# A decoder layer: keys and values projected from operands split in two, and the order of the context stage's side work changed

## The diff under test

Weights `wk`, `wv` are split once by VectorE into high and low fp32r parts. The context of a batch is loaded once instead of twice, and VectorE splits it with a cast (slot 1) and a subtract (slot 4); one column of zeros makes it 376 wide. Keys and values are then three fp32r matmuls each. Keys move from slots 0 and 2 to slots 8 and 10, queries from slot 4 to 3, values from slots 6, 8, 10 to 2, 4, 6 and from two to three batches ahead. On SyncE's queue the store of the key parts stands at a batch's begin, the shift row goes ahead of the query store, and the stack loads come last. GpSimd does the residual add and the queries first, then the keys. Forty semaphore increments ahead of TensorE's work are gone.

```diff
PAIRS = B // 2
-LEAD = 40
+SCE = SC + 1
 def attention_phase(nc, m, ctx, io):
...
     idb = sb("idb", [128, 128], BF16)
-    ctxK = sb("ctxK", [C, SC])
-    ctxV = sb("ctxV", [C, SC])
+    wkp = [sb(f"wkp{i}", [C, E], F32R) for i in range(2)]
+    wvp = [sb(f"wvp{i}", [C, E], F32R) for i in range(2)]
+    ctxr = sb("ctxr", [C, SCE])
+    ctxp = [[sb(f"ctxp{j}{i}", [C, SCE], F32R) for i in range(2)] for j in range(2)]
     kf = sb("kf", [128, KE, SC])
...
     def pieces(p, j):
         b = p * 2 + j
-        todo = {0: ("k", b + 4, 0), 2: ("k", b + 4, 1), 4: ("q", p + 2 + j, 1 - j), 6: ("v", b + 2, 0), 8: ("v", b + 2, 1), 10: ("v", b + 2, 2)}
+        todo = {8: ("k", b + 4, 0), 10: ("k", b + 4, 1), 3: ("q", p + 2 + j, 1 - j), 2: ("v", b + 3, 0), 4: ("v", b + 3, 1), 6: ("v", b + 3, 2)}
         if isinstance(p, int) and p == -2 and j == 0:
-            todo[3] = ("q", 0, 0)
+            todo[1] = ("q", 0, 0)
         return {slot: x for slot, x in todo.items() if there(x[1], N if x[0] == "q" else B)}
     def evicted(kind, q, i):
...
         @block.sync
         def _(sp):
-            sp.dma_start(ctxK[:, :], io["ctxT"][:, 0:SC]).then_inc(s["ctxK_in"], 16)
+            sp.wait_ge(s["ctx_clear"], 1)
+            sp.dma_start(ctxr[:, 0:SC], io["ctxT"][:, 0:SC]).then_inc(s["ctx_in"], 16)
             for dst, src in ((wk[:, :], io["Wk"]), (wv[:, :], io["Wv"]), (wq[:, :, :], io["Wq"].rearrange("(k p) n -> p k n", p=128)),
...
                 for j in range(2):
                     b = p * 2 + j
-                    if there(b + 2, B):
-                        after(sp, s["v_ps"], (b + 2) * CHUNKS)
+                    keep_tokens(b - 2, j)
+                    if there(b + 3, B):
+                        sp.wait_ge(s["k3"], (b + 4) * KE)
                         apart(sp, m)
-                        sp.dma_start(ctxV[:, :], io["ctxT"][:, bass.ds((b + 2) * SC, SC)]).then_inc(s["ctxV_in"], 16)
+                        sp.dma_start(kscr[bass.ds(b + 3, 1)].rearrange("a c t p n -> p (a c t) n"), kp[:, :, :, :].rearrange("p c t n -> p (c t) n")).then_inc(s["kscr_in"], 16)
+                    if there(b + 5, B):
+                        sp.wait_ge(s["ctx_low"], b + 5)
+                        apart(sp, m)
+                        sp.dma_start(ctxr[:, 0:SC], io["ctxT"][:, bass.ds((b + 5) * SC, SC)]).then_inc(s["ctx_in"], 16)
+                    shift_row(b + 1, 1 - j, k if j == 0 else nk)
+                    if j == 0 and there(p + 2, N):
+                        sp.wait_ge(s["q3"], p + 3)
+                        apart(sp, m)
+                        sp.dma_start(qscr[bass.ds((p + 2) * 2, 2)].rearrange("b c t p n -> p (b c t) n"), qp[:, :, :, :, :].rearrange("p b c t n -> p (b c t) n")).then_inc(s["qscr_in"], 16)
                     if there(b + 3, B):
...
                         load_stack(b + 3, p + 1 + j, 1 - j, nk if j == 0 else k)
-                    keep_tokens(b - 2, j)
-                    if there(b + 5, B):
-                        sp.wait_ge(s["k_ps"], (b + 5) * KE)
-                        apart(sp, m)
-                        sp.dma_start(ctxK[:, :], io["ctxT"][:, bass.ds((b + 5) * SC, SC)]).then_inc(s["ctxK_in"], 16)
-                    shift_row(b + 1, 1 - j, k if j == 0 else nk)
-                    if there(b + 4, B):
-                        sp.wait_ge(s["k3"], (b + 5) * KE)
-                        apart(sp, m)
-                        sp.dma_start(kscr[bass.ds(b + 4, 1)].rearrange("a c t p n -> p (a c t) n"), kp[:, :, :, :].rearrange("p c t n -> p (c t) n")).then_inc(s["kscr_in"], 16)
-                    if j == 0 and there(p + 2, N):
-                        sp.wait_ge(s["q3"], p + 3)
-                        apart(sp, m)
-                        sp.dma_start(qscr[bass.ds((p + 2) * 2, 2)].rearrange("b c t p n -> p (b c t) n"), qp[:, :, :, :, :].rearrange("p b c t n -> p (b c t) n")).then_inc(s["qscr_in"], 16)
             steps(sp, -2, 2, N - 4, N + 2, step)
...
         def _(pe):
...
             pe.wait_ge(s["ready"], 1)
-            for _ in range(LEAD):
-                apart(pe, m)
-            def project(kind, q, i, prior):
+            pe.wait_ge(s["w_low"], 2)
+            def project(kind, q, i, jq, prior):
                 after(pe, *prior)
                 if kind == "k":
-                    pe.wait_ge(s["ctxK_in"], (q + 1) * 16)
-                    pe.matmul(pj[:, 0:SC], wk[:, i * 128:(i + 1) * 128], ctxK[:, :], start=True, stop=True).then_inc(s["k_ps"], 1)
+                    pe.wait_ge(s["ctx_low"], q + 1)
+                    product(pe, pj[:, 0:SCE], [w[:, i * 128:(i + 1) * 128] for w in wkp], [c[:, :] for c in ctxp[jq]], True, True).then_inc(s["k_ps"], 1)
                 elif kind == "q":
...
                 else:
-                    pe.wait_ge(s["ctxV_in"], (q + 1) * 16)
-                    pe.matmul(pj[:, 0:E], ctxV[:, CHUNK[i]:CHUNK[i] + 128], wv[:, :], start=True, stop=True).then_inc(s["v_ps"], 1)
+                    pe.wait_ge(s["ctx_low"], q + 1)
+                    product(pe, pj[:, 0:E], [c[:, CHUNK[i]:CHUNK[i] + 128] for c in ctxp[jq]], [w[:, :] for w in wvp], True, True).then_inc(s["v_ps"], 1)
             def prior(p, j, slot):
...
                                 after(pe, s["q_sb"], q * 2 + i)
-                            project(kind, q, i, prior(p, j, slot))
+                            project(kind, q, i, 1 - j if kind == "v" else j, prior(p, j, slot))
                         if there(b - 2, B) and slot == 0:
...
         @block.vector
         def _(dve):
+            dve.memset(ctxr[:, SC:SCE], 0.0).then_inc(s["ctx_clear"], 1)
             dve.memset(ones[:, :], 1.0).then_inc(s["ones_done"], 1)
...
             dve.tensor_scalar(bqs[:, :], bq[:, :], DK ** -0.5, None, ALU.mult).then_inc(s["ready"], 1)
+            for w, parts in ((wk, wkp), (wv, wvp)):
+                high(dve, parts[0][:, :], w[:, :]).then_inc(s["w_high"], 1)
+            dve.wait_ge(s["w_high"], 2)
+            for w, parts in ((wk, wkp), (wv, wvp)):
+                dve.tensor_tensor(parts[1][:, :], w[:, :], parts[0][:, :], ALU.subtract).then_inc(s["w_low"], 1)
             dve.memset(pv_bank[:, :], 0.0)
...
             for j in range(2):
...
                 for j in range(2):
...
                     for slot in range(SLOTS):
+                        if slot == 1 and there(b + 4, B):
+                            dve.wait_ge(s["ctx_in"], (b + 5) * 16)
+                            after(dve, s["v_ps"], (b + 3) * CHUNKS)
+                            apart(dve, m)
+                            high(dve, ctxp[j][0][:, :], ctxr[:, :]).then_inc(s["ctx_high"], 1)
+                        if slot == 4 and there(b + 4, B):
+                            dve.wait_ge(s["ctx_high"], b + 5)
+                            apart(dve, m)
+                            dve.tensor_tensor(ctxp[j][1][:, :], ctxr[:, :], ctxp[j][0][:, :], ALU.subtract).then_inc(s["ctx_low"], 1)
                         if there(b - 1, B) and slot == 3:
...
                                 after(act, s["pv_ps"], (q - 3) * SLOTS)
-                                act.activation(V[nk][:, j, i, :, 0:DK], pj[:, 0:E].rearrange("p (h d) -> p h d", h=NH), ACT.Identity, scale=vmask[:, i:i + 1]).then_inc(s["v_sb"], 1)
+                                act.activation(V[nk if j == 0 else k][:, 1 - j, i, :, 0:DK], pj[:, 0:E].rearrange("p (h d) -> p h d", h=NH), ACT.Identity, scale=vmask[:, i:i + 1]).then_inc(s["v_sb"], 1)
             steps(act, -2, 2, N - 4, N + 1, step)
         @block.gpsimd
...
             def step(p, half, k):
                 for j in range(2):
                     b = p * 2 + j
+                    if there(b - 2, B):
+                        pool.wait_ge(s["x2_done"], b - 1)
+                        apart(pool, m)
+                        pool.tensor_tensor(m.xres[:, bass.ds(b - 2, 1), :].rearrange("p a e -> p (a e)"), x2[j][:, :], m.b2_rows[:, :], ALU.add).then_inc(s["x2_kept"], 1)
+                    if j == 0 and there(p + 2, N):
+                        pool.wait_ge(s["q_sb"], (p + 3) * 2)
+                        after(pool, s["qscr_in"], (p + 2) * 16)
+                        apart(pool, m)
+                        high(pool, qp[:, :, 0], qf[:, :, :, :]).then_inc(s["q1"], 1)
+                        pool.wait_ge(s["q1"], p + 3)
+                        pool.tensor_tensor(qr[:, :, :, :], qf[:, :, :, :], qp[:, :, 0], ALU.subtract).then_inc(s["q_rest"], 1)
+                        pool.wait_ge(s["q_rest"], p + 3)
+                        apart(pool, m)
+                        high(pool, qp[:, :, 1], qr[:, :, :, :]).then_inc(s["q2"], 1)
+                        pool.wait_ge(s["q2"], p + 3)
+                        pool.tensor_tensor(qp[:, :, 2], qr[:, :, :, :], qp[:, :, 1], ALU.subtract).then_inc(s["q3"], 1)
                     if there(b + 4, B):
...
                             pool.tensor_tensor(kr[:, t, :], kf[:, t, :], kp[:, 0, t, :], ALU.subtract).then_inc(s["k_rest"], 1)
```

(19 more changed lines are left out.)

## What the kernel has to compute

```python
q = (x @ Wq + bq)            # x: 32 x 112 x 256
k = (ctx @ Wk + bk)          # ctx: 32 x 375 x 128, Wk: 128 x 256
v = (ctx @ Wv + bv)
scores = einsum('bhqd,bhkd->bhqk', q, k) / sqrt(16)
attn = softmax(scores)
out = einsum('bhqk,bhkd->bhqd', attn, v) @ Wo + bo
x = layernorm(x + out)
```

## Where the time went without the edit

| | before |
|---|---|
| time, median of 3 (lowest to highest) | 1156.37 us (1151.95 to 1158.4) |
| profiled execution, its own time | 1155.42 us |
| its span | 1153.5 us |
| TensorE matmul busy (PE) | 957.8 us, 83% |
| TensorE weight load busy (PEld, beside PE) | 757.9 us, 66% |
| VectorE busy (DVE) | 805.3 us, 70% |
| ScalarE busy (ACT) | 576.6 us, 50% |
| GpSimd busy (POOL) | 579.1 us, 50% |

### Its profile

The page is one execution under the profiler, slowest core; times in us unless marked ns, Lnnn a source line. Parts: engine busy times, 40 slices in busy tenths (PEclk is TensorE's granted clock), DMA queues, the critical chain, the costliest instruction groups (busy, mean ns, idle before and its releaser), DMA issues. The chain is left out here.

```text
span 1153.5 us, 27759 instructions
## 1 busy us (share of the span) xinstructions
PE 957.8 (83%) x9176; PEld 757.9 (66%) x9176; DVE 805.3 (70%) x1459; ACT 576.6 (50%) x1172; POOL 579.1 (50%) x679
## 2 busy tenths in 40 slices
PE   3677787788724799999999999999984799999996
PEld 2677777777612466666666666676663588888776
DVE  3689999999642466666666666666753967777775
ACT  1455555555311266667766766667772213332222
POOL 4666667666355555555555555555201533333333
PEclk9799999999955699999999999999996799999999
DMA  4100110100015877777777766777601100000001
GB/s 124 33 25 17 32 32 16 32 24 8 16 43 127 215 172 171 180 182 177 165 183 175 168 175 171 167 176 182 152 4 52 43 5 21 21 20 19 18 19 32
DMA packets 88739, 103.68 MB, mean 90 GB/s; under 512 B 33586, under 2 KB 81780, under 8 KB 85492
## 3 DMA queue, kind: packets, MB, share of 16 engines
q1 hardware_dynamic: 88676, 102.87, 36.1%
HBM read 74.81 MB, written 27.87 MB: 89 GB/s over the span
## 5 line engine op out<-in xcount | busy, mean ns | idle before, releaser
L895 DVE TENSOR_REDUCE nm<-bank 112x1 bf16<-112x375 f32 (+1 forms) x352 | 243.5, 723 | 112.2 <-PE bank L804 112.0
L931 ACT ACTIVATE PT<-bank 128x448 f32<-128x448 f32 x384 | 205.3, 545 | 146.9 <-PE bank L817 144.3
L804 PE MATMUL bank<-KS,QS 126*112 126x375 bf16 x512 | 141.8, 338 | 10.8 <-ACT mT L956 5.2
L817 PEld LDWEIGHTS bank<-QS,KS 127*128 127x128 bf16 x1536 | 109.7, 98 | 59.1 <-ACT PT L931 10.9
L817 PE MATMUL bank<-QS,KS 127*128 127x112 bf16 x1536 | 139.3, 213 | 8.4 <-DMA QS<-mT 5.4
L1313 POOL TENSOR_TENSOR hT<-h,hT 128x448 fp32r<-128x448 f32 x64 | 81.7, 1310 | 128.5 <-DVE hT L123 128.5
L1278 ACT ACTIVATE h<-bank,b 128x448 f32<-128x448 f32 x64 | 40.7, 636 | 123.7 <-PE bank L1153 119.6
L130 PEld LDWEIGHTS bank<-w,hT 128*112 128x112 f32 x768 | 94.5, 177 | 8.5 <-issue 6.0
L130 PE MATMUL bank<-w,hT 128*112 128x256 f32 x768 | 98.9, 285 | 1.4 <-POOL hT L1313 1.4
L782 PE MATMUL bank<-PT,V 128*17 128x112 f32 x3072 | 98.5, 261 | 0.2 <-ACT aT L936 0.2
L1019 POOL TENSOR_TENSOR xres<-x,b_rows 112x256 f32 (+1 forms) x32 | 23.2, 726 | 148.2 <-DVE x L912 148.2
(11 more groups left out here) (161 smaller groups left out, 2032.8 us busy)
## 6 DMA issues: line engine op xcount, KB each, us to landing
k_parts<-kp SPq DMA_DIRECT2D x32, 562.5 KB, 5.0
KS<-k_parts SPq DMA_DIRECT2D x32, 562.5 KB, 5.3
KS<-k_parts SPq DMA_DIRECT2D x32, 375.0 KB, 5.9
ctxK<-in_ctxT SPq DMA_DIRECT2D x32, 187.5 KB, 2.8
KS<-k_parts SPq DMA_DIRECT2D x32, 187.5 KB, 6.0
ctxV<-in_ctxT SPq DMA_DIRECT2D x32, 187.5 KB, 3.9
q_parts<-qp SPq DMA_DIRECT2D x16, 336.0 KB, 4.4
QS<-q_parts SPq DMA_DIRECT2D x32, 168.0 KB, 5.6
```

Source lines behind the costliest of these rows:

```text
L804: mm = pe.matmul(mx_bank[bank_of(g, h - first)][0:S, 0:SC], QS[kk][jj][0:SHIFT_ROW, h, :], KS[kk][jj][0:SHIFT_ROW, h, :], start=True, stop ...
L817: mm = pe.matmul(st_bank[slot % 2][:, i * S:(i + 1) * S], KS[k][j][:, u * 4 + i, CHUNK[c]:CHUNK[c] + 128], QS[k][j][:, u * 4 + i, :], star ...
L895: dve.tensor_reduce(nm[:, first:first + n], src, AX.X, ALU.max, negate=True).then_inc(s["max_done"], 1)
L931: act.activation(PT[(j * SLOTS + slot) % RING][:, :], st_bank[slot % 2][:, 0:W], ACT.Exp).then_inc(s["pt_done"], 1)
```

## Expected

The prediction took TensorE to set the attention stage's pace: 11 us saved by shorter products, minus 4 us and minus 1 us at the begin, gives about 6 us gained, so 1150 us, range 1133 to 1167 us.

## On the chip

The edit hardly moved the run time (+0.45%).

The kernel after takes 1160.62 us (median of 9 runs, 1159.12 to 1163.47) against 1156.37 us: a ratio of 1.0045, 95% interval 1.0028 to 1.0062. It became slower by 4 to 5 us; a gain of 6 us, to 1150 us, was forecast. The profiled execution took 1159.12 us, its span is 1157.3 us.

What follows compares the result with a forecast made beforehand.

Steps and rivals of the forecast that it cites:

- TensorE sets the pace, so only its time counts: Attention stage: TensorE busy 29.35 of 30.3 us in two batches; only its time removed, or waits before it, moves the end.
- Key and value products save 0.35 us a batch, 11 us in all: TensorE, attention loop: three fp32r passes per product save 0.22 us on two keys and 0.12 us on three values per batch.
- the 0.17 us for a pass of 376 columns: TensorE key product: one fp32r pass at full clock, scaled from 0.240 us at 448 columns; three passes 0.51 us.
- the changeovers of 0.12 and 0.07 us: TensorE: time added to the three passes, 0.12 us for a key product (0.51 us) and 0.07 for a value product (0.39).
- VectorE's splitting takes 1 to 2 us a batch and is mostly hidden, as VectorE has 5 us idle: Attention loop: cast and subtract of 128x376 fit VectorE's 5 us idle per batch; its maxima may lag TensorE one group.
- 1 us lost at the begin: Attention stage's begin: first projection waits behind VectorE's memsets, context load no longer behind the stack loads; 1 us lost.
- Waits of 0.1 to 0.2 us a batch: Attention loop: the part of VectorE's added splitting work not hidden returns as waits of 0.1 to 0.2 us a batch.
- the strongest way to the other side: Attention loop: keys in slots 8, 10 and VectorE's operations in 1, 4 delay maxima; TensorE waits 0.6 us a batch, 1165 us.

## Afterwards

### Why the prediction was wrong

A gain of 6 us was forecast, and the kernel became 4 to 5 us slower: inside the stated range of 1133 to 1167 us, but the other way. The main cause of the outcome, a gain that did not come, is that the change loaded slots 1 to 6 of a batch on two engines at once, each close to full, so that the time saved on TensorE turned into waiting. Left as it is, the kernel takes 1160.6 us with a batch every 15.28 us. With only the query projection moved out of ScalarE's way it took 1159.4 us, with only VectorE's splitting moved to where VectorE idled (and the context load moved ahead for it) 1161.3 us, and with both 1152.0 us, a batch every 14.86 us. The kernel before took 1154.8 to 1156.4 us beside them, a batch every 15.22 us. In the two profiled executions, 3.8 us apart, the loop between the third and the twenty-ninth batch accounts for 1.8 us of the loss and the stage's end for 2.7 us, while the begin gained 1.1 us. So the two full engines explain why nothing was gained; most of the small loss on top is the end, whose cause is open.

- *TensorE sets the pace, so only its time counts.* This is the step that failed. It held for the kernel before (29.35 of 30.3 us busy), and it was carried over to the kernel after, where the work of each slot is another. Slots 0 to 6 lost two key products, got two value products and two VectorE operations. TensorE then waited 0.56 us a batch for the bank that ScalarE had not emptied, and its busy time fell to 28.20 us of 30.3 while the pitch went from 15.22 to 15.28 us.
- *Key and value products save 0.35 us a batch, 11 us in all.* The mechanism was right, the size a little high. With the three passes alone in the old order, and no splitting on VectorE, the pitch fell by 0.28 us and the stage by 6.6 us; the whole kernel gained 3.2 us by its medians (1151.7 beside 1154.9). In the kernel after a key product took 0.60 us and a value product 0.47 us, where 0.63 and 0.46 us were forecast. The key product came that near partly by luck: no row shows the 0.17 us for a pass of 376 columns or the changeovers of 0.12 and 0.07 us. Scaling the 256-column pass of 0.129 us gives an estimate of 0.19 us a pass, so three passes fill 0.57 of the 0.60 us.
- *VectorE's splitting takes 1 to 2 us a batch and is mostly hidden, as VectorE has 5 us idle.* The two operations took 0.89 us, less than forecast. But the idle time was counted over the whole batch: 3.0 us of it lie in one gap in slots 7 and 8 of the kernel after, and from the first maximum to the end of slot 6, 7.4 us, VectorE had less than 1 us free. The splitting there costs nothing visible as long as ScalarE holds TensorE up anyway; it holds TensorE up once ScalarE no longer does.
- *1 us lost at the begin.* The begin gained 1.1 us up to the third batch: the first key product moved from 343.7 to 359.7 us behind VectorE's memsets, but the later context loads no longer stood behind the stack loads (before, the keys of the second and third batch waited 6.9 and 7.4 us for theirs). The sign was wrong and the size small.
- *Waits of 0.1 to 0.2 us a batch come back, and the strongest way to the other side has 0.6 us a batch and 1165 us.* That way had the place right on VectorE's side alone. It did not name ScalarE, whose eviction of slot 4's value stands behind logarithm, reciprocal, query and exponent. Against the pitch of 14.94 us that the passes alone reach, 0.34 us a batch came back.
- *Not foreseen: the stage's end.* The last shift row landed 3.3 us after its issue, where the median of the kernel after is 1.7 us; TensorE waited 2.14 us for it (before 0.52 us), and in the 2.5 us behind it the granted clock was 0.50, the lower of its two levels (1.2 GHz), so that four matmuls took 0.56 us instead of 0.37. After waits of 2.20 and 1.90 us in two of the variants the clock stayed at 1.00. The stage's end took 2.7 us more in this execution. In the profiles of the four variants of the new order with three passes the wait was 1.90 to 2.41 us, in the one with f32 products 0.55 us. The queue does not tell them apart: the next issue comes 1.7 us behind the row before and after. Why the row lands late was not tried and is open. It is part of the measured outcome and no part of the 8 to 9 us above, since the variant with both edits has it too.

The page "Perfetto Trace Analysis" of the Trainium skill says under "Optimization Strategies" that where the matmul engine idles for other engines, those that block it are to be optimized. The traces agree, and show one thing more: two engines can block it in the same slots, and then taking away the wait that the trace names (14.3 us in 25 batches) moves the time by nothing.

### What to carry to other kernels

Work that is taken off the busiest engine is worth only what the next engine allows in the same slots; read idle time there, not over the whole period. Before moving an operation to an engine "with room", look where its gap lies. And when removing the wait that the trace names gives nothing, look for what has taken its place in that run's trace, and try both removals together before dropping either.

### What the runs showed of the hardware

An operation of VectorE and a cast or subtract of GpSimd that overlap in time can stretch one of the two. In the kernel after, GpSimd's cast of 375 columns, whose median is 499 ns, took up to 1331 ns. From GpSimd's timeline of the kernel after, two stretched ones, over VectorE's cast at 608.92 and its subtract at 612.34, which are shown with the result:

```profile
608.30 1.32 POOL L123 CAST kp<-kf 128x375 bf16<-128x375 f32 x1 [1.45 <-ACT kf L977]
...
611.93 1.31 POOL L123 CAST kp<-kr 128x375 bf16<-128x375 f32 x1
```

With VectorE's splitting moved to slot 7 none of GpSimd's casts of the keys took more than 537 ns, and none more than 632 ns with the query projection moved as well. With VectorE's operations cut to 8 columns it was the other way round: all of those casts stayed at 491 to 514 ns, and VectorE's cast of 8 columns took 826 ns (median). One of them, beside a subtract of GpSimd:

```profile
609.24 0.91 POOL L1032 TENSOR_TENSOR kr<-kf,kp 128x375 f32<-128x375 f32 x1
```

```profile
609.29 0.89 DVE L123 CAST ctxp<-ctxr 128x8 fp32r<-128x8 f32 x1
```

Which of the two pays differs from case to case, and cutting VectorE's cast by 47 times in columns made it longer, not shorter. The page "SBUF — State Buffer" of the Trainium skill, in "Who interferes with whom", describes an exclusive lock on a pair of ports that the two engines share, and says that the order of issue decides who blocks. The durations above agree with a lock. The recorded order agrees in the last pair, where GpSimd began first, but not in the first two, where GpSimd's cast began 0.62 and 0.41 us ahead of VectorE's operation and was the one stretched. No run here separates the lock from another cause.
